# Slice gathering: GpSimd normalises the tokens of a pair, and VectorE copies the turned tokens for ScalarE

## What was changed

GpSimd now normalises each pair, four pairs ahead of the preparation of the weights and the other twelve behind it; its first pair waits until VectorE has the reciprocal roots and the column of ones. The copy of the transposed pair out of PSUM goes from ScalarE to VectorE, at the place where VectorE normalised.

```diff
--- before.py
+++ after.py
@@ -579,14 +579,24 @@
 
         @block.gpsimd
         def _(pool):
+            def normalise(u):
+
+                pool.wait_ge(gathered_pair, u + 1)
+                for q in range(2):
+                    t = 2 * u + q
+                    ins = nc.gpsimd.tensor_scalar(xn[:, u % 4, q, 1:F], core.x[:, t, 1:F], mean[:, t:t + 1],
+                                                  rstd[:, t:t + 1], ALU.subtract, ALU.mult)
+                ins.then_inc(normed, 1)
+
+            pool.wait_ge(rooted, 3)
+            for u in range(4):
+                normalise(u)
             core.mixer_weights.prepare(core, pool)
+            for u in range(4, pairs):
+                normalise(u)
 
         @block.scalar
         def _(act):
-            def copy_turned(u, b):
-                act.wait_ge(turned, u + 1)
-                nc.scalar.activation(xnT[:, b, :, :], xnT_ps[:, b, 0:2, :], ACT.Copy).then_inc(xnT_ready, 1)
-
             def exponentials(u, b):
                 act.wait_ge(top_ready, u + 1)
 
@@ -602,8 +612,6 @@
                 nc.scalar.activation(swT[:, b, :], turn_ps[:, :], ACT.Copy).then_inc(swT_ready, 1)
 
             def step(k, m):
-                if k + 1 < pairs:
-                    copy_turned(k + 1, (m + 1) % 2)
                 if k < pairs:
                     exponentials(k, m % 2)
                 if k >= 2:
@@ -611,21 +619,15 @@
 
             act.wait_ge(rooted, 1)
             nc.scalar.activation(root[:, :], var_eps[:, :], ACT.Sqrt).then_inc(rooted, 1)
-            copy_turned(0, 0)
             steps(step)
 
         @block.vector
         def _(dve):
             own = core.own(dve)
 
-            def normalise(u, m):
-
-                dve.wait_ge(gathered_pair, u + 1)
-                for q in range(2):
-                    t = 2 * u + q
-                    ins = nc.vector.tensor_scalar(xn[:, m, q, 1:F], core.x[:, t, 1:F], mean[:, t:t + 1],
-                                                  rstd[:, t:t + 1], ALU.subtract, ALU.mult)
-                ins.then_inc(normed, 1)
+            def copy_turned(u, b):
+                dve.wait_ge(turned, u + 1)
+                nc.vector.tensor_copy(xnT[:, b, :, :], xnT_ps[:, b, 0:2, :]).then_inc(xnT_ready, 1)
 
             def maximum(u, b):
                 dve.wait_ge(logits_done, u + 1)
@@ -643,7 +645,7 @@
 
             def step(k, m):
                 if k + 1 < pairs:
-                    normalise(k + 1, (m + 1) % 4)
+                    copy_turned(k + 1, (m + 1) % 2)
                 if k < pairs:
                     maximum(k, m % 2)
                 if 1 <= k <= pairs:
@@ -655,7 +657,8 @@
             dve.wait_ge(rooted, 2)
             own(nc.vector.reciprocal(rstd[:, :], root[:, :]))
             own(nc.vector.memset(xn[:, :, :, 0:1], 1.0))
-            normalise(0, 0)
+            dve.sem_inc(rooted, 1)
+            copy_turned(0, 0)
             steps(step)
             dve.wait_ge(gath_done, 1)
             own(nc.vector.tensor_scalar(inv_norm[:, :], gath[:, :, 0], EPS, None, ALU.add))
```

## The computation

```python
x = (x - mean(x)) / sqrt(var(x) + 1e-5)              # the layer norm ahead
xm = (x @ W_x.T + b_x).reshape(B, N, H, P).transpose(0, 2, 1, 3)
sw = softmax((xm @ W_slice.T + b_slice) / temp, axis=-1)
snorm = sw.sum(2)
st = jnp.einsum('bhnc,bhng->bhgc', fx, sw) / (snorm + 1e-05)[..., None]
```

## Where the time went without the edit

| what | us |
|---|---|
| time, median of 3 | 1123.11 (1119.97 to 1123.44) |
| time of the profiled execution | 1120.78 |
| its span | 1119.0 |
| TensorE busy | 1000.3 (89%) |
| VectorE busy | 776.4 (69%) |
| ScalarE busy | 583.0 (52%) |
| GpSimd busy | 27.8 (2%) |
| slice gathering, first to last maximum | 304.2 to 372.7 |
| in its stretch 330 to 350: TensorE, VectorE, ScalarE, GpSimd busy | 19.35, 19.55, 18.38, 0.00 |

### Profiler output for the unedited kernel

The page is one execution under the profiler, slowest core; times in us unless marked ns, Lnnn a source line. Parts: engine busy times, 40 slices in busy tenths (PEclk is TensorE's granted clock), DMA queues, the critical chain, the costliest instruction groups (busy, mean ns, idle before and its releaser), DMA issues. The chain is left out here.

```text
span 1119.0 us, 11788 instructions
## 1 busy us (share of the span) xinstructions
PE 1000.3 (89%) x3976; PEld 503.1 (45%) x3980; DVE 776.4 (69%) x1219; ACT 583.0 (52%) x1057; POOL 27.8 (2%) x44
## 2 busy tenths in 40 slices
PE   1787889999789888779999999899999999999997
PEld 1333333444456767524444443344444444445554
DVE  4333344544699664889898999998876599957643
ACT  4444433221589542775555554547656666645564
POOL 0000000000010010100000000000000020000000
PEclk9999999999899898979999999999999999999999
DMA  8999999998343385400000000000000999448784
GB/s 286 418 420 421 419 417 419 419 401 287 120 159 114 136 294 215 160 1 0 1 1 1 1 1 1 0 1 1 0 1 0 340 171 216 132 150 296 278 312 170
DMA packets 75074, 200.80 MB, mean 179 GB/s; under 512 B 7013, under 2 KB 21381, under 8 KB 66566
## 3 DMA queue, kind: packets, MB, share of 16 engines
q1 hardware_dynamic: 69158, 185.63, 43.9%
q0 software_dynamic: 5856, 14.42, 5.9%
HBM read 140.26 MB, written 17.83 MB: 141 GB/s over the span
## 5 line engine op out<-in xcount | busy, mean ns | idle before, releaser
L1766 PE MATMUL late_psum<-att_z,keep_x 128*128 128x512 f32 x1024 | 456.3, 601 | 15.7 <-DVE att_z L1562 11.4
L1533 ACT ACTIVATE att_z<-rows_r_rows,attn_token 128x2048 f32<-128x2048 f32 x127 | 265.8, 2094 | 196.4 <-PE late_psum L1766 196.4
L1562 DVE SCALAR_TENSOR_TENSOR att_z<-att_z,attn_token,masked_mask 128x2048 f32<-128x2048 f32 x127 | 297.1, 2345 | 44.1 <-ACT att_z L1533 42.6
L1766 PEld LDWEIGHTS late_psum<-att_z,keep_x 128*128 128x128 f32 x1024 | 191.8, 191 | 260.9 <-issue 230.5
L484 PE MATMUL gcn_acc<-gcnp_cols,gcnp_y 128*128 128x512 f32 x480 | 215.9, 607 | 43.2 <-DMA gcnp_cols<-in_adjT 41.5
L484 PEld LDWEIGHTS gcn_acc<-gcnp_cols,gcnp_y 128*128 128x128 f32 x480 | 91.2, 194 | 167.3 <-issue 163.1
L361 ACT ACTIVATE gcnp_rows<-gcnp_rows 128x1344 f32<-128x1344 f32 (+7 forms) x56 | 75.8, 1353 | 148.4 <-DMA gcnp_rows<-in_adj 148.0
L427 DVE TENSOR_SCALAR masked_mask<-gcnp_cols 128x2048 uint8<-128x2048 f32 x64 | 77.0, 1221 | 19.7 <-DMA gcnp_cols<-in_adjT 19.6
L1571 DVE TENSOR_SCALAR att_lower<-att_z,attn_token 128x2048 uint8<-128x2048 f32 x64 | 82.2, 1286 | 6.5
L2009 ACT ACTIVATE mlp_hT<-late_psum,masked_mask 128x64 f32<-128x64 f32 x256 | 56.1, 328 | 36.7 <-PE late_psum L2145 36.4
L2054 DVE COPY mlp_rows<-late_psum 128x256 f32<-128x256 f32 x64 | 27.1, 423 | 46.3 <-PE late_psum L2136 36.2
(11 more groups left out here) (328 smaller groups left out, 855.0 us busy)
## 6 DMA issues: line engine op xcount, KB each, us to landing
gcnp_cols<-in_adjT SPq DMA_DIRECT2D x64, 1024.0 KB, 10.5
mlp_picked<-masked_mask SPq DMA_DIRECT2D x60, 512.0 KB, 3.5
masked_mask<-in_L_ffn_WrT SPq DMA_DIRECT2D x2, 4096.0 KB, 19.7
masked_mask<-masked_mask POOLq DMA_DIRECT2D x2, 4096.0 KB, 39.1
gcnp_rows<-in_adj SPq DMA_DIRECT2D x12, 672.0 KB, 8.6
gcnp_rows<-in_adj SPq DMA_DIRECT2D x8, 928.0 KB, 10.3
gcnp_rows<-in_adj SPq DMA_DIRECT2D x8, 800.0 KB, 12.0
scat_swT<-swT_scratch SPq DMA_DIRECT2D x12, 512.0 KB, 4.8
```

The costliest lines, as they stand in the source:

```text
L1533: nc.scalar.activation(z[:, n % RING, :], core.r_rows[:, half * HALF:(half + 1) * HALF], ACT.Relu, scale=core.token[:, j, LOW:LOW + 1], bi ...
L1562: nc.vector.scalar_tensor_tensor(out=zn, in0=zn, scalar=core.token[:, j, HIGH:HIGH + 1], in1=core.mask[:, j, half * HALF:(half + 1) * HALF ...
L1766: last = nc.tensor.matmul(core.psum[:, ACC_BANKS[p][half][k], :], core.x[:, j, :], z[:, n % RING, k * BANK:(k + 1) * BANK], start=j == 0, ...
```

## Forecast, written ahead of the run

VectorE was taken to set the pace in the slice gathering. Its saving, the later first pair and the stall at pair 4 summed as -1.5 + 0.6 + 2.5, about +1.5 us: 1124.0 us, within 1119.5 to 1128.5.

## On the chip

Change in run time: +1.1%.

The changed kernel takes 1135.87 us, the median of 4 runs (1132.26 to 1137.49), against 1123.28 us before in the same comparison: a ratio of 1.0114 with a 95% interval of 1.0085 to 1.0143. It is slower by 12.6 us, outside the forecast range. The profiled execution of after took 1136.84 us, 16.1 us more than that of before. Of these, 12.5 us lie between the stage's first operation on VectorE and the first one behind its last gathering (296.29 to 383.50 before, 297.80 to 397.50 now); 1.5 us lie ahead of the stage and 2.1 us behind it, which is within the spread of the runs of one kernel (5 us).

What follows compares the result with a forecast made beforehand.

Steps and rivals of the forecast that it cites:

- is hidden four pairs ahead: Slice gathering: GpSimd's normalise, about 1.2 us a pair, was to stay hidden four pairs ahead, except at the first pair.
- a pair takes GpSimd 1.2 us: GpSimd's normalise in the slice gathering: 0.58 us per 128x128 tensor_scalar, so about 1.2 us a pair.
- GpSimd's reads might stretch VectorE's long operations: Slice gathering, strongest way to a slower end: 0.25 us a pair or 4 us more, giving 1128.
- VectorE saves 0.06 to 0.12 us a pair: Slice gathering: VectorE loses the normalise and gains a PSUM copy, saving 1 to 2 us in 16 pairs.
- the tie that the prediction named: VectorE's copy waits for TensorE's transposes; a hand-over of about 0.06 us each way may eat part of the saving.
- the first pair starts 0.6 us later: Start of the slice gathering: GpSimd's first pair isn't hidden, so it starts some 0.6 us later.
- stalls pair 4 once by 2 to 3 us: Weights' preparation on GpSimd between pairs 3 and 4: TensorE and VectorE both stand some 2 to 3 us, once.
- 4.57 us each: Spacing of the slice gathering's maxima before the change, taken as 4.57 us throughout, putting the fourth at 317.9.
- The sum without the loop: Net of the forecast's terms for the slice gathering: -1.5 + 0.6 + 2.5, about +1.5 us.

## Review

### Why the prediction was wrong

The main cause of the measured 12.6 us is a closed loop through GpSimd, made long by a collision. A pair may be normalised only when the pair four before it has been gathered, and the transposes that stand just ahead of the next gathering need it. GpSimd takes 2.67 us for that, TensorE 2.66 us for transposes, gathering and turning back; with the hand-overs a step is 5.49 us in place of 4.56. With six slots in place of four, and nothing else different, the kernel took 1123.81 us against 1121.85 us before the change; with VectorE's two-input product replaced by an operation as long with one input, 1124.67 us. Either edit alone leaves a loss of 2 to 3 us. With the copy given back to ScalarE alone it still took 1132.97 us; the copy on VectorE adds to the collision (a mean step of 5.41 us with it, 5.01 without), but with six slots it stays on VectorE and the mean step is 4.49 us.

- That GpSimd's work "is hidden four pairs ahead" is the step that failed: an overlap that the ring doesn't give. The ring has four slots, but the slot of pair u comes free in TensorE's step u-2, and its transposes stand in step u-1, behind one group of products. Those products take 1.88 us (341.64 to 343.52), and that was all the time there was to hide in, in every step.
- That a pair takes GpSimd 1.2 us was too little. Undisturbed it takes 1.62 us (the first eight tiles 6.46 us). Beside VectorE's product it takes 2.67 us. With 1.62 us the loop would be 4.44 us, shorter than VectorE's old step, an estimate from the steady step. With the one-input operation in the product's place the steps were 4.44 and 4.78 us in turn, and TensorE no longer waited for GpSimd.
- That GpSimd's reads might stretch VectorE's long operations, by 4 us in all, was the right collision with the wrong loser. Its 0.25 us a pair stood on no row. VectorE's product kept its 1.22 us; GpSimd's second tile stood still for about 1.05 us of it. The Trainium skill, in "SBUF — State Buffer" under "SBUF: two separate sides", says that a GpSimd operation that reads SBUF and a VectorE operation with two SBUF inputs share a pair of ports as an exclusive lock, and that the loser blocks fully. The traces agree: 2.67 us a pair with the product beside it, 1.62 us with a reduction of the same length. One pair doesn't fit a block for a whole instruction: there the product began 0.30 us after GpSimd's second tile, the two were under way together for 0.52 us, and neither took longer. The trace of the kernel before already held a sign, the one product that ran beside GpSimd's two-input operation, 1.99 us in place of 1.23:

```profile
315.44 1.27 POOL L753 TENSOR_TENSOR slice_w_fxT<-slice_w_fxT,slice_w_fx 128x512 f32<-128x512 f32 x1
...
315.80 1.99 DVE L642 TENSOR_TENSOR slice_sw<-rows_r_rows,slig_inv 128x1024 f32<-128x1024 f32 x1
```

- That VectorE saves 0.06 to 0.12 us a pair, 1 to 2 us in all, was about right where GpSimd isn't waited for. With six slots the mean step was 4.49 us against 4.55, and the last twelve steps took 53.3 us against 54.5, 1.2 us less, of which the last step alone gave 0.5. VectorE itself had more to give: the normalise held it 0.55 us and the copy holds it 0.34 (345.10 to 345.44), not the 0.42 that one copy lasts. With six slots the steps were 4.34 us and 4.61 us in turn, and in the longer ones the copy waited 0.18 us for the transposes, the tie that the prediction named.
- That the first pair starts 0.6 us later was mis-sized, at the head of the stage (its first operation on VectorE to its first maximum). GpSimd's first pair reaches TensorE 1.73 us after its start (300.21 to 301.94) where VectorE's took 0.66 us; and the copy of the second pair, with its transposes, now stands ahead of the first maximum, 0.81 us after the products' end in place of 0.04. The head measured 9.9 us in place of 7.9, 2.0 us more.
- That the preparation of the next stage's weights, which GpSimd does between pairs 3 and 4, stalls pair 4 once by 2 to 3 us was right in kind. GpSimd had pair 4 normalised at 322.63 (320.76 + 1.87), where 321 was forecast, and TensorE stood 1.87 us for it; between the first and the fourth maximum (VectorE takes one for each pair) the stage lost 1.7 us (15.8 us in place of 14.0). That isn't the stall alone. The early steps were not 4.57 us each, as the prediction took them, but 2.96, 5.76 and 5.30 us, so that the fourth maximum stood at 318.23 and not at 317.9; after the change they are 4.72, 4.34 and 6.70. The first of them grew with the second pair's products, which took 3.78 us (307.87) at a granted clock of 0.50 (307.8 to 311.7), the level of 1.2 GHz, in place of 2.06 us at 0.95 (305 to 307.8). TensorE had stood 7.72 us ahead of its first transposes (301.94), and 6.53 before the change (299.23).

The sum without the loop was +1.5 us; with six slots the kernel measured +2.0 us. That they lie so close is partly luck: in the stage, the head gave +2.0 us for a forecast 0.6, the early steps +1.5 for 2.5, and the rest -1.2 for -1.5. Of the 12.8 us by which the last maximum fell back behind the stage's first operation (89.3 us in place of 76.5), 2.0 are the head, 1.7 the early steps, and 9.0 the last twelve steps, where the loop runs; with six slots these twelve took 10.2 us less than with four (53.3 in place of 63.6).

### What to carry to other kernels

A ring's depth doesn't say how far ahead a producer may run: follow one slot from the instruction that frees it to the one that needs it again, in the order of the engine between them, and compare that stretch with the producer's time. When work moves to GpSimd, look at what VectorE does in the same moment: a two-input operation on SBUF can hold GpSimd up for most of its length (1.05 us of 1.22 here), and by how much hangs on which began first. If the loop then closes, more slots are the first remedy; here two more gave back all but 2 us.

### What the runs showed of the hardware

- GpSimd's tensor_scalar of 128x127 with two scalars per partition took 0.81 us a tile, where its 128x128 operation with one constant took 0.57 us in the runs with six slots, with the sum for the product and with the copy on ScalarE. In the profiled run after the change the latter took 1.25 us beside VectorE's product (315.71, the product from 315.33 to 316.55).
- The collision goes either way: in the kernel before, the one product that ran beside GpSimd's two-input operation took 1.99 us in place of 1.23.
- A few tenths of a microsecond decide. A product that began 0.12 us behind GpSimd's second tile held that up (1.87 us in place of 0.82); one that began 0.30 us behind such a tile (359.46) cost it nothing, and kept its own 1.22 us. Why that product began late isn't shown, and it wasn't GpSimd's doing alone: the same 0.21 us wait stands at the same pair where a one-input sum takes the product's place.

```profile
353.53 1.22 DVE L645 TENSOR_REDUCE slig_total<-rows_r_rows 128x16 f32<-128x1024 f32 x1 [0.21 <-DVE slig_inv L641]
```

- A short operation with one input can be caught too: VectorE's sign change of 128x16 values takes 0.17 us, and 1.02 us at 317.25 in the run with six slots, beside GpSimd's two-input operation (316.97 to 318.24).
- A reduction of 1024 elements from SBUF, 1.21 us on VectorE, left GpSimd's pair at 1.62 us.
